# State-space stage of a fused kernel: decay in PSUM, drive on GpSimd, states in pairs

## The diff under test

A unit becomes a pair of states over half of the channels: partitions 0 to 63 carry the even state of a pair, 64 to 127 the odd one, for channels of one half of each block. dt and dt*x are copied by DMA into this layout (`dt2`, `dtx2`); B goes to DRAM and comes back by DMA, spread over 64 partitions each. The decay is made into two PSUM banks, one block of 512 columns at a time; each is scanned by itself. GpSimd makes the drive of all columns, the softplus sum and the product of dt and x, and the B/C split. The read-out is done in halves of two blocks. TensorE sums the two states of a pair with a 128 x 64 matrix into 64 partitions each. The projections share one PSUM bank in a phase with a core, and ScalarE's copies out of it stand at listed pieces. The residual goes through DRAM. The weights load ahead of the first phase. The diff, cut:

```diff
+        NP = NS // 2
+        U, HS, SLOTS = NS, P // 2, 2 * NS
-        decay, drive = sb("decay", [P, 2, IC, S], F32), sb("drive", [P, 2, IC, S], F32)
+        b_bc = sb("b_bc", [P, 2, S], F32)
+        drive = sb("drive", [P, 2, IC, S], F32)
...
-        ya, bb, cb, pp = pb("ya", [P, IC, S]), pb("bb", [P, S]), pb("cb", [P, S]), pb("pp", [P, 2, S])
+        ya, decay, cb, pp = pb("ya", [P, IC, S]), pb("decay", [P, 2, S]), pb("cb", [P, S]), pb("pp", [P, S])
...
+                    def spread(dst, src, ready, loaded):
+                        sp.wait_ge(ready, 2)
+                        for h in range(2):
+                            for k in range(2):
+                                sp.dma_start(dst[k * HS:k * HS + HS, h, :, :], src[h * HS:h * HS + HS, :, :]).then_inc(loaded, 16)
...
+                    if prologue:
+                        spread(other["dt2"], dt, t["dt_ready"], t["dt_loaded"])
...
+                        spread(other["dtx2"], soft, t["dtx_ready"], t["dtx_loaded"])
+                        sp.wait_ge(t["pp_taken"], turn["X"] + 1)
+                        sp.dma_start(other["b_d"], xd[0:NS, :]).then_inc(t["b_stored"], 16)
+                        sp.wait_ge(t["b_stored"], 16)
+                        load_b(NP)
+                        load_b(NP + 1)
...
                     if ahead:
+                        sp.wait_ge(t["base_ready"], 1)
+                        sp.dma_start(token_major(x_out_d[bass.ds(ahead_row * S, S), :]), x_in[:, :, :]).then_inc(t["base_stored"], 16)
+                        sp.wait_ge(t["base_stored"], 16)
...
-                        nc.gpsimd.tensor_tensor(drive[:, m % 2, :, 0:TP], source["dtx"][:, :, 0:TP], over_blocks(b_bc[:, m % 2, :], TP),
+                            pool.wait_ge(t["scan_done"], IC * (m - 1))
+                        nc.gpsimd.tensor_tensor(drive[:, m % 2, :, :], unit_of(source["dtx2"], m), over_blocks(b_bc[:, p % 2, :]),
                                                 ALU.mult).then_inc(t["drive_ready"], 1)
...
+                        nc.gpsimd.tensor_tensor(dt[:, half, :], dt[:, half, :], soft[:, half, :], ALU.add).then_inc(t["dt_ready"], 1)
...
+                        nc.gpsimd.tensor_tensor(soft[:, half, :], dt[:, half, :], xb[:, half, :], ALU.mult).then_inc(t["dtx_ready"], 1)
...
+                        if prologue and m == 12:
+                            add_soft(0)
+                            add_soft(1)
+                            weigh(0)
+                            weigh(1)
+                        if prologue and m in (13, 14):
+                            split_b_c(m - 13)
...
+                    def make_decay(k):
+                        m, i = k // IC, k % IC
+                        source = cur if m < U else other
...
+                        if core:
+                            act.wait_ge(t["scan_done"], k - 1)
+                        nc.scalar.activation(decay[:, k % 2, :], source["dt2"][:, m % 2, i, :], ACT.Exp,
+                                             scale=a_neg[:, m % 2, i, m // 2 % NP:m // 2 % NP + 1]).then_inc(t["decay_ready"], 1)
...
                     def normalise():
                         act.wait_ge(t["coef_ready"], 1)
+                        if prologue:
+                            act.wait_ge(t["dtx_loaded"], 64)
...
+                    takes = {4: "T0", 5: "T1", 7: "I0", 11: "I1", 13: "I2", 15: "C0", 17: "C1", 21: "C2", 22: "I3", 25: "C3",
+                             29: "D0", 32: "D1", 35: "D2", 41: "D3", 49: "X", 57: "Z0", 60: "Z1", 63: "Z2", 64: "Z3"}
...
+                    for k in range(2, IC * U + 2):
+                        if has_piece(k):
+                            make_decay(k)
+                        if prologue and k in takes:
+                            take(takes[k])
+                        if prologue and k == 25:
+                            silu_x()
+                        if prologue and k == 42:
+                            exp_soft()
+                        if prologue and k == 44:
+                            ln_soft()
+                        if core and k == 47:
+                            gate_activation()
+                        if ahead and k == 59:
                             normalise()
+                        if ahead and k == 63:
+                            make_base()
...
-                        nc.vector.tensor_tensor_scan(flat(state[:, n % NSLOT, :, :]), flat(decay[:, n % 2, :, :]),
-                                                     flat(drive[:, n % 2, :, :]), 0.0, ALU.mult, ALU.add).then_inc(t["scan_done"], 1)
+                            nc.vector.tensor_tensor_scan(state[:, n % NSLOT, i, :], decay[:, k % 2, :], drive[:, n % 2, i, :],
+                                                         0.0, ALU.mult, ALU.add).then_inc(t["scan_done"], 1)
...
-                    def drive_part(m):
...
+                    for s in range(SLOTS):
+                        n, half = s // 2, s % 2
+                        if core and n + 1 < U:
+                            scan(n + 1, half)
                         if core:
+                            read_out(n, half)
...
+                    def add_half(p, half, end_group=False):
+                        if not end_group:
+                            pe.wait_ge(t["read_ready"], 4 * p + 3 + half)
+                        for i in (2 * half, 2 * half + 1):
+                            for h in range(2):
+                                last = nc.tensor.matmul(ya[h * HS:h * HS + HS, i, :], fold2[:, :], state[:, (2 * p + h) % NSLOT, i, :],
+                                                        start=False, stop=end_group)
+                        last.then_inc(t["sum_done"], 1)
```

More of the change, by code:

```diff
@@ L741, in mamba_stage @@
         now_weight = sb("now_weight", [P, 2, TT], F32)
-        expert_rows = [sb(f"expert_rows{k}", [P, TT, D], F32) for k in range(2)]
-        xn, out = expert_rows[0], sb("out", [P, TT, D], F32)
+        expert_rows = sb("expert_rows", [P, 2, TT, D], F32)
+        xn, out = expert_rows[:, 0, :, :], sb("out", [P, TT, D], F32)
+        soft = expert_rows[:, :, :, :].rearrange("p k q d -> p (k q d)").rearrange("p (c s) -> p c s", c=IC)
         x_t = sb("x_t", [P, DC, S], F32)
-        bc_res = out[0:96, 0:2, :].rearrange("p q d -> p (q d)")
@@ L746, in mamba_stage @@
[L746 to L760, removed]
-        decay, drive = sb("decay", [P, 2, IC, S], F32), sb("drive", [P, 2, IC, S], F32)
+        xd = sb("xd", [96, S], F32)
+        xd_res = out[0:96, 0:2, :].rearrange("p q d -> p (q d)")
+        padded, xb = sb("padded", [P, IC, KC - 1 + S], F32), sb("xb", [P, IC, S], F32)
+        dt = padded[:, :, KC - 1:]
+        x_in = sb("x_in", [P, TT, D], F32)
@@ L762, in mamba_stage @@
+        scale_r, shift_r = sb("scale_r", [P, TT], F32), sb("shift_r", [P, TT], F32)
+        rows = [{"zs": sb(f"zs{k}", [P, IC, S], F32),
+                 "dt2": sb(f"dt2_{k}", [P, 2, IC, S], F32), "dtx2": sb(f"dtx2_{k}", [P, 2, IC, S], F32),
+                 "bc": sb(f"bc{k}", [96, S], BF16), "b_d": b_rows_d[k]} for k in range(2)]
+        b_bc = sb("b_bc", [P, 2, S], F32)
+        drive = sb("drive", [P, 2, IC, S], F32)
         state = sb("state", [P, NSLOT, IC, S], F32)
-        ya, bb, cb, pp = pb("ya", [P, IC, S]), pb("bb", [P, S]), pb("cb", [P, S]), pb("pp", [P, 2, S])
@@ L786, in _ @@
                 nc.gpsimd.memset(neghalf[:, :], -0.5).then_inc(setup["pool_filled"], 1)
-                for row in rows:
-                    nc.gpsimd.memset(row["padded"][:, :, 0:KC - 1], 0.0).then_inc(setup["pool_filled"], 1)
-                nc.gpsimd.memset(decay[:, :, :, 0:1], 0.0).then_inc(setup["pool_filled"], 1)
+                nc.gpsimd.memset(padded[:, :, 0:KC - 1], 0.0).then_inc(setup["pool_filled"], 1)
             @block.scalar
@@ L829, in phase, with bank, has_unit, has_piece @@
             ahead, epilogue = ahead_row is not None, last_row is not None
-            end = NS + 2 if prologue else NS
-            def made(m):
-                return m - 1 if core else m - NS + 1
+            uses = ["T0", "T1", "I0", "I1", "I2", "C0", "C1", "C2", "I3", "C3", "D0", "D1", "D2", "D3"] if prologue else []
+            uses += ["O0", "O1"] if epilogue else []
+            uses += ["X", "Z0", "Z1", "Z2", "Z3"] if prologue else []
+            banks = [pp[:, :]] if core else [pp[:, :], cb[:, :]]
+            turn = {name: i for i, name in enumerate(uses)}
+            def bank(name):
+                return banks[turn[name] % len(banks)]
+            def has_unit(m):
+                return core if m < U else prologue and m < U + 2
+            def has_piece(k):
+                return core if k < IC * U else prologue and k < IC * U + 2
+            def pieces_to(k):
+                return k - 1 if core else k - IC * U + 1
+            def drives_to(m):
+                return m - 1 if core else m - U + 1
+            def unit_of(source, m):
+                return source[:, m % 2, :, :]
             with nc.Block() as block:
```

(162 more changed lines are left out.)

385 lines of the change are left out of this document (145 added, 240 removed).

## The program it belongs to

```python
x_b = silu(conv(x_b))                                  # d_inner = 512, d_state = 16
B_mat, C_mat = split(x_b @ w_xproj)
dt = softplus(x_b @ w_dt + b_dt)
def step(h, ins):
    dt_t, B_t, C_t, x_t = ins
    A_bar = exp(dt_t[:, :, None] * A[None])
    B_bar = dt_t[:, :, None] * B_t[:, None, :]
    h = A_bar * h + B_bar * x_t[:, :, None]
    y_t = einsum('bdn,bn->bd', h, C_t)
    return (h, y_t)
_, y = scan(step, h0, (dt, B_mat, C_mat, x_b))
y = (y + D * x_b) * silu(z)
return y @ w_out + residual
```

## The kernel as it stood

| what | value |
|---|---|
| median of 3 runs | 3300.95 us (3300.72 to 3309.82) |
| profiled execution, its own time | 3302.49 us |
| span of the profiled execution | 3300.7 us |
| VectorE busy | 2060.1 us (62%) |
| TensorE busy | 2685.8 us (81%) |
| ScalarE busy | 1275.5 us (39%) |
| GpSimd busy | 1228.3 us (37%) |
| granted clock, mean | 0.907 |

### One profiled run, no edit

How to read it: one execution, slowest core, us unless ns; L and a number is a source line. 1 busy time by engine, 2 the same in 40 slices (tenths; PEclk the granted TensorE clock), 3 DMA queues, 4 the chain that set the end, 5 groups by cost and what they waited for, 6 DMA issues and landing times. The chain is left out here.

```text
span 3300.7 us, 33565 instructions
## 1 busy us (share of the span) xinstructions
PE 2685.8 (81%) x10168; PEld 1331.2 (40%) x10168; DVE 2060.1 (62%) x2761; ACT 1275.5 (39%) x2148; POOL 1228.3 (37%) x725
## 2 busy tenths in 40 slices
PE   5888888988369999947787888888888674899994
PEld 3333333433235555523333343433334232455552
DVE  3777777776342232215989889898989984222224
ACT  1454444455122222225545454555555423222221
POOL 2121222211315555502534444443433642455552
PEclk8898999989669999968999999999999896899997
DMA  4433123330441111120000000000000005311114
GB/s 89 52 46 50 30 44 47 40 46 8 177 177 44 44 45 44 41 84 19 0 20 7 19 7 19 25 0 25 0 7 7 0 12 220 144 44 44 45 44 171
DMA packets 109534, 163.91 MB, mean 50 GB/s; under 512 B 16340, under 2 KB 90964, under 8 KB 107220
## 3 DMA queue, kind: packets, MB, share of 16 engines
q1 hardware_dynamic: 81144, 111.75, 13.5%
q0 software_dynamic: 13632, 37.24, 3.7%
q10 hardware_dynamic: 14592, 12.85, 1.2%
HBM read 96.78 MB, written 39.58 MB: 41 GB/s over the span
## 5 line engine op out<-in xcount | busy, mean ns | idle before, releaser
L867 POOL TENSOR_TENSOR mamba_drive<-mamba_dtx,mamba_b_bc 128x1280 f32<-128x1280 f32 x128 | 461.2, 3603 | 681.3 <-ACT mamba_b_bc L957 656.0
L993 DVE TENSOR_TENSOR_SCAN mamba_state<-mamba_decay,mamba_drive 128x2048 f32<-128x2048 f32 x128 | 575.0, 4493 | 71.5 <-POOL mamba_drive L867 38.8
L1670 PE MATMUL moe_h<-moe_w_all,moe_xs_t 128*128 x1136 | 538.7, 597 | 0.0
L1180 PE MATMUL mamba_ya<-mamba_state,mamba_ident 128*128 128x512 f32 x1024 | 483.1, 616 | 0.9 <-PEq L63 0.9
L454 DVE TENSOR_REDUCE att_negmax<-att_ring 128x1 f32<-128x512 f32 x512 | 347.3, 688 | 158.6 <-PE att_ring L582 146.6
L949 ACT ACTIVATE mamba_decay<-mamba_padded,mamba_a_neg 128x511 f32<-128x511 f32 x512 | 327.3, 712 | 142.9 <-DVE mamba_state L993 142.4
L402 ACT ACTIVATE att_probs<-att_st 128x512 f32<-128x512 f32 x512 | 288.4, 598 | 240.9 <-PE att_st L607 121.0
L1600 POOL TENSOR_TENSOR moe_hid<-moe_up,moe_sil 128x512 f32<-128x512 f32 x142 | 179.0, 1261 | 344.3 <-issue 314.8
L1180 PEld LDWEIGHTS mamba_ya<-mamba_state,mamba_ident 128*128 128x128 f32 x1024 | 202.7, 198 | 233.3 <-issue 226.1
L999 DVE TENSOR_TENSOR mamba_state<-mamba_state,mamba_cb 128x2048 f32<-128x2048 f32 x128 | 289.6, 2263 | 9.9 <-PE mamba_cb L1107 9.9
L1687 PE MATMUL moe_opx<-moe_w_all,moe_hid_t 128*128 x1136 | 282.2, 391 | 1.5 <-ACT moe_hid_t L1620 1.5
(11 more groups left out here) (238 smaller groups left out, 3695.4 us busy)
## 6 DMA issues: line engine op xcount, KB each, us to landing
moe_w_all<-in_w_all SPq DMA_DIRECT2D x16, 1536.0 KB, 18.3
att_q<-att_part SPq DMA_DIRECT2D x96, 128.0 KB, 4.5
att_k<-att_part SPq DMA_DIRECT2D x96, 128.0 KB, 4.9
moe_b_all<-in_b_all SPq DMA_DIRECT2D x16, 640.0 KB, 19.7
moe_x_rows<-x_rows SPq DMA_DIRECT2D x8, 1024.0 KB, 9.1
normed_rows<-moe_w_all ACTq DMA_DIRECT2D x8, 1024.0 KB, 21.8
mamba_expert_rows<-pair_rows SPq DMA_DIRECT2D x16, 512.0 KB, 4.7
moe_pair<-pair_rows SPq DMA_DIRECT2D x8, 1024.0 KB, 13.0
```

Source lines behind the costliest of these rows:

```text
L867: nc.gpsimd.tensor_tensor(drive[:, m % 2, :, 0:TP], source["dtx"][:, :, 0:TP], over_blocks(b_bc[:, m % 2, :], TP), ALU.mult).then_inc(t["d ...
L993: nc.vector.tensor_tensor_scan(flat(state[:, n % NSLOT, :, :]), flat(decay[:, n % 2, :, :]), flat(drive[:, n % 2, :, :]), 0.0, ALU.mult, A ...
L1180: last = nc.tensor.matmul(ya_banks[i], ident[:, :], state[:, n % NSLOT, i, :], start=False, stop=end_group)
L1670: last = nc.tensor.matmul(out[:, i % 2, :], xs_t[:, i % 2, c, :], w_all[:, bass.ds(e * WE + at + c * HID, HID)], start=(c == 0), stop=(c = ...
```

## Measured

The edit saved 3.1% of the run time.

The changed kernel takes 3201.2 us (median of 4 runs, 3188.69 to 3204.15) against 3302.9 us before, a ratio of 0.9694 with a 95% interval of 0.9673 to 0.9714: about 101 us less.

What follows compares the result with a forecast made beforehand. VectorE was taken to set the pace: 121 us of work plus waits made about 140 us a row, 10 less, times 8 rows = 80 less. Filling the pipeline adds 20, so net 60 less: 3240 us, range 3180 to 3300.

Steps and rivals of the forecast that it cites:

- the main mechanism: State-space stage: with the decay in PSUM, VectorE's scan and GpSimd's drive product were expected to run side by side.
- 121 us of work a row: State-space stage: VectorE's work left in each row after the removals and the addition for short scans, about 121 us.
- the shorter scans: VectorE's scans: four short ones for one add about 0.2 us a unit, 3 us a row.
- The drive part of 0.95 us a unit: VectorE's share of the drive product goes: 16 x 0.95 = 15 us a row.
- the softplus work: VectorE's softplus sum and product go, 2 x 2.28 us a row.
- the B/C split: VectorE's work on the B/C split goes, about 3 us a row.
- The whole product on GpSimd: GpSimd's drive product of 2048 elements takes some 4.65 us a unit, beside VectorE's 6.9.
- GpSimd's softplus work costs VectorE about 4 us a row: State-space stage: GpSimd's 9.3 us of softplus work costs about 4 us a row.
- ScalarE's functions with table loads cost about 6 us a row: ScalarE, two pieces ahead: each function between two table loads costs VectorE 1.5 to 2.5 us, about 6 a row.
- The boundary costs 8 to 9 us a row: At the boundary of each row, with its store: a cost of 8 to 9 us.
- The sum over rows: State-space stage: about 140 us a row, 10 less, times 8 rows = 80 us less.
- Filling the pipeline: Once, by GpSimd's four large operations and the copies to the other partitions: about 20 us more.

## Afterwards

### Why the prediction was right, and where its sum was off

Forecast were 3240 us, 60 less, in a range of 3180 to 3300. Measured were 3201.2 us, 101 less. The direction and the main mechanism held; the gain was two thirds larger than forecast, one of the forecast costs was not there, and two waits were not foreseen.

**The main cause.** The decay in PSUM lets GpSimd's drive product and VectorE's scan run at the same time. So GpSimd can take over work at no cost to the scans, and VectorE, which sets the pace, sheds 18.0 us of busy time in a row of 150 (136.6 to 118.6). Moving the decay buffers alone back into SBUF took the kernel from 3201 to 3551 us, 250 us above the kernel before: the other parts of the change together, without this one, lose. With the decay in SBUF a pair of scans issued during a product takes 5.83 us instead of 2.33. The prediction's step, that a scan with one operand in PSUM would neither hold GpSimd off nor be held, is shown by both engines after: between 1700 and 2300 us the 71 products take 4497 to 4569 ns, 63 of them with scans beside them, and the 282 scans 1194 to 1225 ns. The Trainium skill, "SBUF — State Buffer", section "Who interferes with whom", says that a VectorE instruction with two SBUF inputs and a GpSimd instruction that reads SBUF exclude each other, and that one with at most one SBUF input, outside the modes that use both ports, does not contend. The traces agree on all counts: a scan with both operands in SBUF and a product take turns in either order (before, a product behind a scan took 6.92 us instead of 2.91; with the decay in SBUF, scans behind a product 5.83 instead of 2.33), while the scan with its decay in PSUM and the read-out do not.

**What VectorE keeps.** The prediction said 121 us of work a row; measured were 118.6. The 121 does not follow from its own terms and the busy time before: 136.6 less 15, 4.6 and 3, plus 3 for the shorter scans, is 117. The drive part of 0.95 us a unit is gone (15 us), the softplus work (4.6) and the B/C split (3) as well; only the softplus work was put back in a run of its own. Four scans of 512 columns start every 1.12 us, 4.49 us in all against 4.34 for one of 2048: 0.15 a unit, where 0.2 was said. One four-column operation that a product holds off, which the prediction did not have, adds 0.9 us a row (1.07 instead of 0.17).

**The whole product on GpSimd.** Said were 4.65 us, measured 4.53. The Trainium skill, "GPSIMD Engine Reference", section "Elementwise — side-by-side cycle accounting", states 4497 ns for an fp32 `tensor_tensor` add of N=2048, and the trace agrees: the fastest of the 71 products took 4497 ns, the median 4532.

**GpSimd's softplus work costs VectorE about 4 us a row: this step failed.** After, the 8.6 us of sums and products run from 2039.2 to 2047.8 us, the drive behind them ends at 2052.3, and the scan that needs it starts at 2053.36 without a wait (GpSimd, then VectorE):

```profile
2039.22 4.30 POOL L935 TENSOR_TENSOR mamba_padded<-mamba_padded,mamba_expert_rows 128x1024 f32<-128x1024 f32 x2
2043.49 4.30 POOL L940 TENSOR_TENSOR mamba_expert_rows<-mamba_padded,mamba_xb 128x1024 f32<-128x1024 f32 x2
2047.76 4.52 POOL L924 TENSOR_TENSOR mamba_drive<-mamba_dtx,mamba_b_bc 128x2048 f32<-128x2048 f32 x1
```

```profile
2052.25 1.19 DVE L1083 TENSOR_TENSOR mamba_state<-mamba_state,mamba_cb 128x1024 f32<-128x1024 f32 x1
2053.36 2.33 DVE L1076 TENSOR_TENSOR_SCAN mamba_state<-mamba_decay,mamba_drive 128x512 f32<-128x512 f32 x2
```

The waits for ScalarE in the same stretch, 2.03 and 0.91 us, had put that scan off by 2.9 us: without them it would have come at 2050.4, 1.9 us before its drive. So the prediction added two waits of which one hides in the other. Put back on VectorE, the same work made the kernel 50 us slower, 7.6 us a row.

**ScalarE's functions with table loads cost about 6 us a row.** Measured were 2.9: VectorE waited 2.03 us behind the logarithm of the softplus and 0.91 behind the silu of the gate. The silu of x was missing among them because VectorE stood still for GpSimd at that moment; with GpSimd's inverse square roots moved one drive product later 1.68 us came to light, 4.6 in all. Two more waits for ScalarE, 0.33 and 0.37 us, stand behind copies and the normalisation, which load no table.

**The boundary costs 8 to 9 us a row.** At the six boundaries from 1672 to 2362 us VectorE stood still for 3.2 to 5.4 us, 4.0 on average, so the term was about twice too large. Two waits were not foreseen at all. GpSimd's inverse square roots stand in its queue ahead of a drive product and wait for VectorE's variance, 2 x 2.3 us a row; one product later the kernel takes 3174.6 us. And GpSimd's split of B and C waits for a store, 4.9 us a row. With a buffer of its own the split no longer waits, but the kernel takes 3199.4 us, the same: 3.9 of the 4.9 us come back as a wait for ScalarE, which waits for the copies of dt times x, and the mean row is only 1.7 us shorter. So VectorE's idle time sums to 18.9 us a row, 19 being forecast, out of other parts: that these sums agree is luck.

**The sum over rows is where the 40 us lie.** Forecast were 10 us a row for 8 rows, from a row of about 140 us; the two full rows shown took 137.5. Between the start of the first scanned row and the last gating product the kernel before took 2710.5 - 1525.0 = 1185.5 us and after 2606.3 - 1542.0 = 1064.3, 121 less, or 15 a row. The four full rows gave 14.6 on average (12.5 in the two shown above); the first row, in which the 4.9 us wait of the split is 1.3 us for ScalarE instead, gave 22.9 (153.7 to 130.8), the last stretch 40.0 (426.9 to 386.9), or 13.3 for each of its three rows of scans. Filling the pipeline costs 12.8 us more (108.5 to 121.3), not 20, and the stage starts 4.2 us later; over all profiled executions that start lay between 1414 and 1432 us, so these 4.2 cannot be put down to the change.

### What to carry to other kernels

While a VectorE operation reads both inputs from SBUF, an operation of GpSimd that reads SBUF does not run beside it: whichever began first made the other wait, in both orders. One operand in PSUM turned the two into parallel engines, here worth 350 us. A wait taken away on one engine is worth what the next wait behind it leaves: one of 4.65 us a row gave 3.9 a row and 27 us of the kernel's time, one of 4.9 us a row gave 1.7 a row and nothing that the kernel's time shows, because copies that were still under way came next.

### What the runs showed of the hardware

An instruction that is held off shows as busy, not as idle: with the decay in SBUF the mean of a scan rose from 1208 to 1982 ns between 1700 and 2300 us, while VectorE's idle time ahead of the scans fell from 71.1 to 32.1 us. The minimum and maximum of a group tell it: 1192 and 5469 ns, where after they were 1194 and 1225. It also hits small operations: the four-column `tensor_scalar` that makes the residual's scale ended within 0.1 us of the end of the drive product under way. It took 1.06 us where it began 1.03 us before that end, 0.31 us where it began 0.29 us before it (with the inverse square roots later), and 0.17 us with no product under way. The Trainium skill, "SBUF — State Buffer", section "Who interferes with whom", counts `tensor_scalar` among those that can take the shared pair, and the trace agrees.

Copying 512 KB from 64 partitions of SBUF to 64 others took 7.0 us (dt) and 8.6 us (dt times x), median to landing, with four such copies under way together; a store of 512 KB queued among them landed after 8.7 us, against 2.9 for the store at the end of the phase.
